# A DLRM tower on one core: projection at the end of its own round, output norms one round on, gathers released at half of the pair products, last reads from two engines

## The chip, the core and the metric

The kernel runs on one core of a Trainium2 chip. The metric is the device time of one execution in microseconds (us), lower is better. The core's engines are PE (TensorE: matmuls and transposes; PEld is its weight load), ACT (ScalarE), DVE (VectorE), POOL (GpSimd, which here only issues gathers) and SP (SyncE, which here only issues transfers). Each walks its own list of instructions in order, and the lists are held together by semaphores alone: what an engine waits for holds up everything that stands behind it on that engine. The kernel is written instruction by instruction, so its source order is each engine's order.

## What is computed

512 samples; each has 26 embedding rows of 64 floats (gathered from tables by `ids`) and 256 dense features.

```
x = layer_norm(dense_t @ Wd.T, gd, bd)                       # 128 per sample
y = layer_norm(einsum('bnd,ed->bne', e, Ws), gs, bs)         # 26 rows of 128
y = layer_norm(einsum('bne,pn->bep', y, Wsi), gsi, bsi)      # 128 rows of 32
T = concatenate([x[:, None, :], swapaxes(y, 1, 2)], axis=1)  # 33 rows of 128
Z = einsum('bnd,bmd->bnm', T, T)                             # pair products
out = layer_norm(Z[:, TRIL_I, TRIL_J] @ Wl.T, gl, bl)        # 528 -> 512
z = out * (arange(512) < 384)
h = maximum(concatenate([z, dense_t]) @ W_top1 + b_top1, 0)  # 512
h = maximum(h @ W_top2 + b_top2, 0)                          # 256
y = h @ W_top3                                               # 1 per sample
```

All of it is float32.

## The kernel before

The samples are cut into 4 chunks of 128 and each chunk into 4 quarters, so there are 16 rounds of 32 samples. A round takes 3 tiles of 128 embedding rows (4 tiles in the first quarter of a chunk). GpSimd gathers a tile with two indirect transfers (L348), so 6 or 8 per round; the gathers of round r wait until the pair products of round r - 2 are done (L336, semaphore `dotted`).

A round on the engines, in the order of the data:

- PE turns the gathered rows (`turn`, L407); ACT copies them to `e_cols` (L621); PE multiplies them with a Gram matrix (`quad`, L426), DVE multiplies and sums (L824, L827), ACT takes the root (`std_n`, L632), DVE the reciprocal and scales the rows to `e_unit` (L850). That is the first inner norm.
- PE mixes the 26 rows of a sample into 32 (`mix`, L415, one weight load for each tile of rows and shape); ACT copies the result in two halves to `f_sb` (L628).
- PE projects both halves to 128 features (`project`, L446, one 128x512 matmul for each half, which the trace lists as two passes); ACT squares them (`y_sq`, L613), DVE sums (`var_p`, L815), ACT takes the root (`std_p`, L636), DVE the reciprocal and scales to `feats` (L837); ACT puts x beside them (L645).
- PE makes the pair products of 32 sample pairs (`dots`, L438, 32 small matmuls); ACT copies them to `z_mine` (L652).

The two stages of the second half run one round late: `project(i-1, 0)` stands in round i between `turn(i)` and `quad(i)`, `project(i-1, 1)` behind `quad(i)`, and `dots(i-1)` at the end of round i, behind `mix(i)`.

Between `mix` and `dots` of some rounds stands other work of PE: the dense layer (L378, rounds 0 to 2), a sum over x (L389, round 0), the weights of the moments (L397, rounds 3 and 4), and the linear layer of a finished chunk (L463, L467: five 128x512 matmuls and one for the moments, rounds 6 and 7, 10 and 11, 14 and 15). For the linear layer the pair products go out to DRAM and come back with pairs on the partitions: SP writes them (L297, L299) and reads them back in six pieces and the moments (L305, L309), all on one semaphore. The weights `wl_sb` of the linear layer are loaded in three parts behind the second, third and fourth gathers (L291), their means are taken by DVE in rounds 2 and 3 (L858), and ACT multiplies its five tiles by their gains, one in round 4 and four in round 5 (L669). The output norm of a chunk (ACT square L684, DVE sum L887, ACT root L688, DVE reciprocal, ACT scale L692, PE `turn_o` L475, ACT save L697) stands in round 8 and in round 12, that of chunk 2 and of the last chunk in the tail. Behind round 15 come the top layers: `top_1` (L482), `top_2` (L545) and `top_3` (L558), for three chunks first (384 columns), then for the last chunk.

The order on PE:

```
def rows_round(i):
    turn(i)
    if i >= 1:
        project(i - 1, 0)
    quad(i)
    if i >= 1:
        project(i - 1, 1)
```

## Time and profile before

| | |
|---|---|
| runs (us) | 226.27, 227.55, 228.28; median 227.55 |
| profiled execution (us) | 225.87, of which span 224.1; mean granted TensorE clock 0.920 |
| busy us (share of span) | PE 159.1 (71%), PEld 97.8 (44%), DVE 100.0 (45%), ACT 92.4 (41%), POOL 102.4 (46%) |
| transfers | 11.70 MB, mean 52 GB/s |
| first `turn` of rounds 0, 1, 15 (us from the span's start) | 17.5, 29.96, 180.85 |
| end of the span (us) | 224.1 |

The span is cut by the first `turn` of each round: what stands ahead of 17.5 us prepares the weights, rounds 0 to 15 follow, and the tail is what comes behind the first `turn` of round 15. No engine is busy all the time: PE, the busiest, has 71%, so the time is set by the chain from engine to engine, round by round, and by PE where its extra work stands in that chain. "Issue" in the chain is time in which an engine waited for nothing that the profile shows.

### The profile page before, as it was taken

How to read it: one execution, taken by the hardware profiler on the slowest of the kernel's cores; microseconds unless marked ns; L12 is line 12 of the kernel's file. 1: busy time of each engine (PE TensorE's matmuls, PEld its weight loads, DVE VectorE, ACT ScalarE, POOL GpSimd, SP SyncE). 2: the span in 40 equal slices, each digit the busy share in tenths (PEclk: the TensorE clock that was granted, in tenths of full speed). 3: DMA queues.
4: the chain of work that ended last, by engine and by line, in shares of the span. 5: the costliest groups of instructions: out<-in, count | busy, mean ns of one | idle time of the engine just before them, and what ended most of it. 6: DMA issues, size and time to landing. Idle time of an engine off the chain costs nothing.

```text
span 224.1 us, 4031 instructions
## 1 busy us (share of the span) xinstructions
PE 159.1 (71%) x1580; PEld 97.8 (44%) x1580; DVE 100.0 (45%) x193; ACT 92.4 (41%) x225; POOL 102.4 (46%) x113
## 2 busy tenths in 40 slices
PE   0693688691969577788357776885577798896986
PEld 0332535441535343445244434454435454663375
DVE  2549228618555716430905464309154736530120
ACT  2612246452246474422363544223635436531143
POOL 3787372757275745675417476755174700000000
PEclk9998599999799999997967999967589999999998
DMA  5615213133001621111106311111063100042000
GB/s 133 227 19 167 59 23 108 23 115 122 15 19 21 161 47 23 21 23 18 23 4 151 50 23 25 26 19 23 3 144 58 23 6 3 0 116 45 0 0 0
DMA packets 19393, 11.70 MB, mean 52 GB/s; under 512 B 14256, under 2 KB 16816, under 8 KB 19376
## 3 DMA queue, kind: packets, MB, share of 16 engines
q1 hardware_dynamic: 16048, 8.05, 13.4%
q0 software_dynamic: 3328, 3.41, 8.5%
q8 instruction: 12, 0.20, 0.3%
q14 instruction: 5, 0.04, 0.1%
HBM read 9.29 MB, written 2.16 MB: 51 GB/s over the span
## 4 chain that ended last, share of the span: by engine, by line
PE 44%; issue 22%; DVE 17%; ACT 8%; DMA 5%; POOL 2%; SPq 2%; DVEq 0%; ACTq 0%
PE proj_ps L446 7%; PE mix_ps L415 7%; PE quad_ps L426 4%; PE dots_ps L438 4%; DVE feats L837 3%; PE o_ps L463 3%; DVE var_p L815 3%; DVE e_prod L824 3%; PE turn_ps L407 2%; PE o_ps L397 2%; POOL e_rows L348 2%; PE turn_ps L463 2%; PE o_ps L378 2%; ACT wl_sb L669 2%; DVE e_unit L850 2%
## 5 line engine op out<-in xcount | busy, mean ns | idle before, releaser
L348 POOL DMA_INDIRECT e_rows<-table_dram,rows_sb x104 | 101.5, 976 | 75.8 <-PE dots_ps L438 42.2
L415 PE MATMUL mix_ps<-mixw_sb,e_unit 128*128 128x192 f32 (+4 forms) x128 | 25.3, 348 | 31.8 <-DVE e_unit L850 16.4
L415 PEld LDWEIGHTS mix_ps<-mixw_sb,e_unit 128*128 128x128 f32 x128 | 22.1, 216 | 44.6 <-DVE e_unit L850 23.3
L824 DVE TENSOR_TENSOR e_prod<-quad_ps,e_rows 128x384 f32<-128x384 f32 (+1 forms) x16 | 9.4, 590 | 70.7 <-issue 40.2
L446 PE MATMUL proj_ps<-f_sb,proj_w 128*128 128x512 f32 x64 | 36.4, 656 | 0.0
L628 ACT COPY f_sb<-mix_ps 64x512 f32<-64x512 f32 x32 | 18.5, 579 | 11.9 <-PE mix_ps L415 7.4
L613 ACT ACTIVATE y_sq<-proj_ps 128x512 f32<-128x512 f32 x32 | 18.8, 588 | 9.1 <-PE proj_ps L446 9.1
L815 DVE TENSOR_REDUCE var_p<-y_sq 128x16 f32<-128x512 f32 x32 | 21.7, 677 | 1.3 <-ACT y_sq L613 1.3
L438 PE MATMUL dots_ps<-feats 128*32 128x33 f32 x1024 | 15.0, 205 | 10.1 <-issue 7.5
L426 PEld LDWEIGHTS quad_ps<-gram,e_cols 128*128 128x128 f32 x104 | 16.1, 225 | 12.3 <-ACT e_cols L621 8.9
L837 DVE TENSOR_TENSOR feats<-proj_ps,rstd_p 128x512 f32<-128x512 f32 x32 | 20.6, 686 | 0.6
L438 PEld LDWEIGHTS dots_ps<-feats 128*32 128x32 f32 x1024 | 12.2, 115 | 19.8 <-issue 15.8
L426 PE MATMUL quad_ps<-gram,e_cols 128*128 128x128 f32 x104 | 17.2, 312 | 1.3 <-issue 0.7
L632 ACT ACTIVATE std_n<-var_n,eps 128x8 f32<-128x8 f32 x16 | 4.8, 300 | 30.4 <-DVE var_n L827 18.2
L652 ACT COPY z_mine<-dots_ps 128x264 f32<-128x264 f32 x16 | 6.0, 377 | 22.7 <-PE dots_ps L438 22.5
L463 PE MATMUL o_ps<-wl_sb,z_pairs 128*128 128x512 f32 x30 | 13.9, 593 | 0.0
L446 PEld LDWEIGHTS proj_ps<-f_sb,proj_w 128*128 128x128 f32 x64 | 11.0, 214 | 0.5 <-issue 0.5
L407 PE MATMUL turn_ps<-small_sb,e_rows 128*128 128x128 f32 x52 | 10.1, 312 | 1.4 <-DMA e_rows<-table_dram,rows_sb 1.2
L636 ACT ACTIVATE std_p<-var_p,eps 128x32 f32<-128x32 f32 x16 | 5.1, 320 | 13.7 <-issue 9.0
L850 DVE TENSOR_TENSOR e_unit<-e_rows,rstd_n 128x384 f32<-128x384 f32 (+1 forms) x16 | 9.5, 596 | 0.5
L827 DVE TENSOR_REDUCE var_n<-e_prod 128x6 f32<-128x384 f32 (+1 forms) x16 | 9.4, 586 | 0.6
L621 ACT COPY e_cols<-turn_ps 128x384 f32<-128x384 f32 (+1 forms) x16 | 8.1, 506 | 3.3 <-PE turn_ps L407 2.7
(124 smaller groups left out, 167.3 us busy)
## 6 DMA issues: line engine op xcount, KB each, us to landing
z_dram<-z_mine SPq DMA_DIRECT2D x4, 512.0 KB
e_rows<-table_dram,rows_sb POOLq DMA_INDIRECT x104
w_sb<-w_dram SPq DMA_DIRECT2D x2, 512.0 KB
wl_sb<-wl_dram SPq DMA_DIRECT2D x2, 512.0 KB
w_sb<-w_dram SPq DMA_DIRECT2D x1, 768.0 KB
z_pairs<-z_dram SPq DMA_DIRECT2D x12, 64.0 KB
dense_sb<-dense_t_dram SPq DMA_DIRECT2D x1, 512.0 KB, 4.7
wl_sb<-wl_dram SPq DMA_DIRECT2D x1, 256.0 KB
```

The costliest lines, as they stand in the source:

```text
L348: pool.indirect_dma_start(out=e_rows[:, chunk, t, D * ab:D * (ab + 1)], out_offset=None, in_=table, in_offset=bass.IndirectOffsetOnAxis(ap ...
L407: mm = pe.transpose(turn_ps[:, P * t:P * (t + 1)], e_rows[:, chunk, t0 + t, :], eye_sb)
L415: mm = pe.matmul(mix_ps[:, PR * at:PR * (at + number)], e_unit[:, t, :], mixw_sb[:, t, lo:lo + number, :].rearrange("k b p -> k (b p)"), s ...
L426: mm = pe.matmul(quad_ps[:, P * t:P * (t + 1)], e_cols[:, q % 2, P * t:P * (t + 1)], gram[:], start=True, stop=True)
L438: mm = pe.matmul(dots_ps[PR * k:PR * (k + 1), (PR + 1) * g:(PR + 1) * (g + 1)], f[:, 2:PR + 2], f[:, 0:PR + 1], start=True, stop=True)
L446: pe.matmul(proj_ps[:, ab, :], proj_w[:], f_sb[:, q % 2, ab, :], start=True, stop=True).then_inc(projected, 1)
L463: pe.matmul(bank[:], pairs_on_rows[:, c, :, :].rearrange("p k g -> p (k g)"), wl_sb[:, c, :], start=(c == 0), stop=False)
L613: act.activation(y_sq[:, QB * ab:QB * (ab + 1), :].rearrange("p b q -> p (b q)"), proj_ps[:, ab, :], ACT.Square).then_inc(sq_ready, 1)
L628: act.copy(f_sb[0:D, q % 2, ab, :], mix_ps[D * ab:D * (ab + 1), :]).then_inc(f_ready, 1)
L815: dve.tensor_reduce(var_p[:, QB * ab:QB * (ab + 1)], y_sq[:, QB * ab:QB * (ab + 1), :], AX.X, ALU.add).then_inc(ssq_ready, 1)
L824: dve.tensor_tensor(e_prod[:, 0:2 * nt, :].rearrange("p a d -> p (a d)"), quad_ps[:, 0:P * nt], e_rows[:, chunk, t0:t0 + nt, :].rearrange( ...
L837: dve.tensor_tensor(feats[:, q % 2, QB * ab:QB * (ab + 1), 2:PR + 2], proj_ps[:, ab, :].rearrange("p (b q) -> p b q", q=PR), rstd_p[:, QB ...
```

## The change

- `project(i, 0)` and `project(i, 1)` stand at the end of round i, behind `mix(i)` and ahead of `dots(i-1)`. On ACT the two squares follow the copies to `f_sb` in the same round. On DVE `var_p` of the round before is the first work of a round, and the reciprocal stands apart.
- Of a chunk's linear layer two matmuls stand between `quad` and `mix`, the rest behind the projections.
- The gathers are released by a new semaphore, `half_dotted`, that the 16th of the 32 pair products raises.
- The output norms of rounds 8 and 12: square, root and scale stand there behind the squares of the round; turning and saving stand in rounds 9 and 13. The square sums on its own (`accum_out`), and the DVE reduction is gone. In the tail DVE scales chunk 2's.
- The weights `wl_sb` are loaded behind the first three gathers, ahead of the rest of `w1`; their means are one round later; the five gains stand together in round 5. The weight product with the owners (`mixw_sb`) is made in four parts. The norm of x stands behind the first `norm_n`, and the sum over x in round 1.
- The last chunk: the sums are written by ACT, and the six reads and the moments are issued by SP (tiles 0, 2, 4 and the moments) and ACT (tiles 1 and 3), with a semaphore for each tile, so that each matmul of the last linear layer waits for its own. One more of the `top_1` groups stands ahead of the last `dots`. The last ReLU of three chunks is shared by ACT and DVE. The PSUM banks are given out anew.

The diff, cut:

```diff
@@ sync
-            sp.wait_ge(gathered[0][0], 32 * tiles_of(0)[1])
+            for q in range(3):
+                sp.wait_ge(gathered[0][q], 32 * tiles_of(q)[1])
+                begin, end = q * KZ // 3, (q + 1) * KZ // 3
+                sp.dma_start(wl_sb[:, begin:end, :], wl[:, begin:end, :]).then_inc(wl_in, 16)
...
+            for piece in LAST_BY_SP:
+                read_piece(sp, last, z_last, piece, z_last_in[piece[0]])
+            sp.wait_ge(s_last_out, 16)
+            read_moments(sp, last, s_last_in)
@@ gpsimd
-                    pool.wait_ge(dotted, i)
+                    pool.wait_ge(half_dotted, i)
@@ tensor
+                    if g == QB // 4 - 1:
+                        mm.then_inc(half_dotted, 1)
                 mm.then_inc(dotted, 1)
...
+                    if is_last(chunk) and c < KZ:
+                        pe.wait_ge(z_last_in[c], 16 * sum(piece[0] == c for piece in PIECES))
...
-            def rows_round(i):
-
+            for i in range(SLOTS - 1):
                 turn(i)
-                if i >= 1:
-                    project(i - 1, 0)
                 quad(i)
-                if i >= 1:
-                    project(i - 1, 1)
-
-            for i in range(SLOTS - 1):
+                if i in (6, 10, 14):
+                    linear(i // 4 - 1, range(0, 2))
+                if i in (7, 11):
+                    linear(i // 4 - 1, range(3, 5))
+                mix(i)
+                project(i, 0)
+                project(i, 1)
                 if i == 1:
-                    pe.wait_ge(xsum_saved, 1)
-                rows_round(i)
-                mix(i)
-                if i == 0:
                     sum_x()
...
                 if i in (6, 10):
-                    linear(i // 4 - 1, range(0, 3))
+                    linear(i // 4 - 1, range(2, 3))
                 if i in (7, 11):
-                    linear(i // 4 - 1, range(3, KZ + 1))
-                if i in (8, 12):
+                    linear(i // 4 - 1, range(KZ, KZ + 1))
+                if i in (9, 13):
                     turn_o(i // 4 - 2)
                 if i == SLOTS - 2:
-                    linear(CHUNKS - 2, range(0, 4))
+                    linear(CHUNKS - 2, range(2, 4))
                 if i >= 1:
                     dots(i - 1)
...
             top_1(0, 0, CHUNKS - 2)
             turn_o(CHUNKS - 2)
             top_1(1, 0, CHUNKS - 2)
+            top_1(2, 0, CHUNKS - 2)
             dots(last)
@@ scalar
             def square_o(chunk):
                 act.wait_ge(o_done, chunk + 1)
-                act.activation(o_sq[:], (o_last_ps if is_last(chunk) else o_ps)[:], ACT.Square).then_inc(osq_done, 1)
+                act.activation(o_sq[:], o_ps[:], ACT.Square, accum_out=o_var[:]).then_inc(osq_done, 1)
...
                 save_cols(i)
                 if i >= 1:
-                    square(i - 1, 0)
+                    root_p(i - 1)
                 root_n(i)
                 if i >= 1:
-                    square(i - 1, 1)
                     place_x(i - 1)
-                    root_p(i - 1)
...
                 save_f(i)
+                square(i, 0)
+                square(i, 1)
...
-                    gain_wl(0, 1)
                 if i == 5:
-                    gain_wl(1, KZ - 1)
+                    gain_wl(0, KZ)
...
                 if i in (8, 12):
+                    square_o(i // 4 - 2)
+                    root_o(i // 4 - 2)
+                    scale_o(i // 4 - 2)
+                if i in (9, 13):
                     save_o(i // 4 - 2)
                 if i >= 1:
                     save_z(i - 1)
...
+            act.wait_ge(z_last_out, 16)
+            for piece in LAST_BY_ACT:
+                read_piece(act, CHUNKS - 1, z_last, piece, z_last_in[piece[0]])
+            relu_1(3, 0, CHUNKS - 1, 0)
@@ vector
+            for i in range(SLOTS):
+                if i >= 1:
+                    variance_p(i - 1, 0)
+                    variance_p(i - 1, 1)
                 variance_n(i)
                 if i >= 1:
-                    variance_p(i - 1, 0)
+                    invert_p(i - 1)
                 norm_n(i)
                 if i >= 1:
-                    variance_p(i - 1, 1)
                     norm_p(i - 1)
+                if i == 0:
+                    norm_x()
...
```

How PE's list stands before, in round 5 (a round with nothing extra): `turn_ps` is the turn, `proj_ps` the two projections of the round before, `quad_ps` and `mix_ps` the quad and the mix of this one, `dots_ps` the pair products of the round before.

```order
L407 MATMUL turn_ps<-small_sb,e_rows 128x128 x3
L446 MATMUL proj_ps<-f_sb,proj_w 128x512
L426 MATMUL quad_ps<-gram,e_cols 128x128 x3
L446 MATMUL proj_ps<-f_sb,proj_w 128x512
L415 MATMUL mix_ps<-mixw_sb,e_unit 128x128
L415 MATMUL mix_ps<-mixw_sb,e_unit 128x192 x2
L415 MATMUL mix_ps<-mixw_sb,e_unit 128x96
L438 MATMUL dots_ps<-feats 32x33 x32
```

The same place after the change, round 5 and the start of round 6 (lines are those of the changed kernel; `o_ps<-wl_sb,z_pairs` is the linear layer).

```order
L424 MATMUL turn_ps<-small_sb,e_rows 128x128 x3
L443 MATMUL quad_ps<-gram,e_cols 128x128 x3
L432 MATMUL mix_ps<-mixw_sb,e_unit 128x128
L432 MATMUL mix_ps<-mixw_sb,e_unit 128x192 x2
L432 MATMUL mix_ps<-mixw_sb,e_unit 128x96
L467 MATMUL proj_ps<-f_sb,proj_w 128x512 x2
L457 MATMUL dots_ps<-feats 32x33 x32
L424 MATMUL turn_ps<-small_sb,e_rows 128x128 x3
L443 MATMUL quad_ps<-gram,e_cols 128x128 x3
L482 MATMUL o_ps<-wl_sb,z_pairs 128x512 x2
L432 MATMUL mix_ps<-mixw_sb,e_unit 128x96
```

Both projections have moved from around the quad to the place between the mix and the pair products; in round 5 nothing stands between quad and mix any more, in round 6 two matmuls of the linear layer do.

ACT's list before, from round 5 to the first copy of round 6 (`e_cols` begins a round, `wl_sb` are the gains, `z_mine` saves the pair products).

```order
L621 COPY e_cols<-turn_ps 128x384
L613 ACTIVATE y_sq<-proj_ps 128x512
L632 ACTIVATE std_n<-var_n,eps 128x8
L613 ACTIVATE y_sq<-proj_ps 128x512
L645 COPY feats<-x_sb 128x16 x2
L636 ACTIVATE std_p<-var_p,eps 128x32
L628 COPY f_sb<-mix_ps 64x512 x2
L669 ACTIVATE wl_sb<-wl_sb,wl_bias,wl_gain 128x512 x4
L652 COPY z_mine<-dots_ps 128x33x8
L621 COPY e_cols<-turn_ps 128x384
```

ACT's list after the change, the same stretch.

```order
L638 COPY e_cols<-turn_ps 128x384
L653 ACTIVATE std_p<-var_p,eps 128x32
L649 ACTIVATE std_n<-var_n,eps 128x8
L662 COPY feats<-x_sb 128x16 x2
L645 COPY f_sb<-mix_ps 64x512 x2
L630 ACTIVATE y_sq<-proj_ps 128x512 x2
L686 ACTIVATE wl_sb<-wl_sb,wl_bias,wl_gain 128x512 x5
L669 COPY z_mine<-dots_ps 128x33x8
L638 COPY e_cols<-turn_ps 128x384
```

The squares have moved behind the copies to `f_sb`, and five gains stand ahead of `z_mine` and the next `e_cols` where four stood.

PE's list in the tail after the change, with the semaphores waited for: two `top_2` products, and then the last linear layer (`o_ps<-wl_sb,z_last`) with its moments.

```order
L562 MATMUL dots_ps<-h_sb,w_sb 128x384 [waits h1_ready]
L562 MATMUL proj_ps<-h_sb,w_sb 128x384
L482 MATMUL o_ps<-wl_sb,z_last 128x512 [waits o_scaled,z_last_in0,moment_ready,wl_ready]
L482 MATMUL o_ps<-wl_sb,z_last 128x512 [waits z_last_in1]
L482 MATMUL o_ps<-wl_sb,z_last 128x512 [waits z_last_in2]
L482 MATMUL o_ps<-wl_sb,z_last 128x512 [waits z_last_in3]
L482 MATMUL o_ps<-wl_sb,z_last 128x512 [waits z_last_in4]
L486 MATMUL o_ps<-moment_w,moment_last 128x512 [waits moments_ready]
```

Before, the first of the five waited for `z_last_moved`, which all six reads and the moments raise, and the others for nothing of their own.

## Rows read from the trace of the kernel before

**Rows 1.** The page, part 4: the chain that ended last, by engine, share of the span.

```profile
PE 44%; issue 22%; DVE 17%; ACT 8%; DMA 5%; POOL 2%; SPq 2%; DVEq 0%; ACTq 0%
```

**Rows 2.** The list of waits: engine, line, releaser: us in total, times, longest us.

```profile
POOL e_rows L348 <- PE dots_ps L438: 42.2, 13, 6.7
DVE wl_mean L858 <- DMA wl_sb<-wl_dram: 5.5, 1, 5.5
```

**Rows 3.** The chain of waits in round 10: start us, us, what.

```profile
126.28 0.94 POOL e_rows L348
...
132.85 2.44 DMA e_rows<-table_dram,rows_sb
135.34 0.55 PE turn_ps L407 x3
```

**Rows 4.** The timeline of round 10: start us, us, engine, line, operation, idle before.

```profile
125.93 0.55 PE L407 MATMUL turn_ps<-small_sb,e_rows 128*128 128x128 f32 x3
...
127.18 0.83 PE L426 MATMUL quad_ps<-gram,e_cols 128*128 128x128 f32 x6
...
130.54 1.36 PE L415 MATMUL mix_ps<-mixw_sb,e_unit 128*128 128x96 f32 x8 [1.67 <-DVE e_unit L850]
...
131.74 2.74 PE L463 MATMUL o_ps<-wl_sb,z_pairs 128*128 128x512 f32 x6
131.86 1.29 DVE L837 TENSOR_TENSOR feats<-proj_ps,rstd_p 128x512 f32<-128x512 f32 x2
131.94 1.19 ACT L628 COPY f_sb<-mix_ps 64x512 f32<-64x512 f32 x2 [0.50 <-PE mix_ps L415]
...
134.41 0.83 PE L438 MATMUL dots_ps<-feats 128*32 128x33 f32 x64
```

**Rows 5.** The timeline: first transposes of rounds 1, 4 and 15.

```profile
29.96 0.49 PE L407 MATMUL turn_ps<-small_sb,e_rows 128*128 128x128 f32 x3
...
61.65 0.65 PE L407 MATMUL turn_ps<-small_sb,e_rows 128*128 128x128 f32 x4
...
180.85 0.55 PE L407 MATMUL turn_ps<-small_sb,e_rows 128*128 128x128 f32 x3
```

**Rows 6.** The timeline, ACT in round 5: four of the five gains.

```profile
78.45 2.22 ACT L669 ACTIVATE wl_sb<-wl_sb,wl_bias,wl_gain 128x512 f32<-128x512 f32 x3
```

**Rows 7.** The timeline of round 12: scaling, turning and saving an output.

```profile
158.80 0.58 ACT L692 ACTIVATE o_unit<-o_ps,o_rstd 128x384 f32<-128x384 f32 x1
159.44 0.90 PE L475 MATMUL o_turn_ps<-small_sb,o_unit 128*128 128x128 f32 x3 [2.82 <-ACT o_unit L692]
160.38 0.81 ACT L697 ACTIVATE o_sb<-o_turn_ps,small_sb 128x128 f32<-128x128 f32 x2 [0.99 <-PE o_turn_ps L475]
```

**Rows 8.** The timeline, mixes of rounds 0, 4 and 12.

```profile
24.40 2.50 PE L415 MATMUL mix_ps<-mixw_sb,e_unit 128*128 128x160 f32 x8 [4.39 <-DVE e_unit L850]
...
67.08 1.19 PE L415 MATMUL mix_ps<-mixw_sb,e_unit 128*128 128x160 f32 x6 [2.07 <-issue]
...
154.17 2.44 PE L415 MATMUL mix_ps<-mixw_sb,e_unit 128*128 128x160 f32 x8 [2.07 <-issue]
```

**Rows 9.** Busy us of each engine in one stretch, and PEclk, the granted clock.

```profile
154.00:156.00 2.00, 1.83 (x6) 1.83 (x7) 1.58 (x4) 0.81 (x2) 0.94 (x1) 0.57 0.17 33
```

**Rows 10.** The timeline of the tail, PE, ACT and the DMA queue of SP.

```profile
194.94 0.77 PE L438 MATMUL dots_ps<-feats 128*32 128x33 f32 x64
...
195.74 0.38 ACT L652 COPY z_mine<-dots_ps 128x264 f32<-128x264 f32 x1 [0.98 <-PE dots_ps L438]
...
199.81 3.40 SPq L305 DMA_DIRECT2D z_last<-z_dram  x6
...
205.68 0.67 PE L463 MATMUL turn_ps<-wl_sb,z_last 128*128 128x512 f32 x1 [1.99 <-DMA moments<-s_dram]
...
211.30 0.60 ACT L684 ACTIVATE o_sq<-turn_ps 128x512 f32<-128x512 f32 x1 [5.54 <-PE turn_ps L467]
...
212.65 0.29 ACT L688 ACTIVATE o_std<-o_var,eps 128x1 f32<-128x1 f32 x1 [0.75 <-DVE o_var L887]
```

More of the change, by code:

```diff
@@ L81 @@
 MOVES = 16 * (len(PIECES) + 1)
+LAST_BY_SP = [piece for piece in PIECES if piece[0] % 2 == 0]
+LAST_BY_ACT = [piece for piece in PIECES if piece[0] % 2 == 1]
 def first_sample(t):
@@ L272, in o_turned_to, with read_piece, read_moments @@
             return o_turn_ps[:, P * j:P * (j + 1)]
+        def read_piece(eng, chunk, pairs_on_rows, piece, semaphore):
+            t, row, band, pair, number = piece
+            eng.dma_start(pairs_on_rows[row:row + number, t, :, :],
+                          z_dram[chunk, band, :, :].rearrange("(k p) (c g) -> (p c) k g", k=4, g=PR)[pair:pair + number, :, :]
+                          ).then_inc(semaphore, 16)
+        def read_moments(eng, chunk, semaphore):
+            eng.dma_start(moments[0:PR, chunk, :, :], s_dram[chunk, :, :].rearrange("(k p) g -> p k g", k=4)
+                          ).then_inc(semaphore, 16)
         @block.sync
@@ L370, in _ @@
             for j in range(KD):
-                mm = pe.matmul(proj_ps[:, 0, :], wd_c[:, j, :], dense_sb[:, j, :], start=(j == 0), stop=(j == KD - 1))
+                mm = pe.matmul(x_ps[:], wd_c[:, j, :], dense_sb[:, j, :], start=(j == 0), stop=(j == KD - 1))
             mm.then_inc(prep_pe, 1)
@@ L388, in sum_x @@
                 pe.wait_ge(x_ready, 1)
-                pe.matmul(xsum_ps, ones[:], x_sb[:], start=True, stop=True).then_inc(xsum_done, 1)
+                pe.matmul(xsum_ps[:], ones[:], x_sb[:], start=True, stop=True).then_inc(xsum_done, 1)
             def weigh_moments(first, number):
@@ L466, in linear @@
                         pe.wait_ge(moments_ready, chunk + 1)
-                        pe.matmul(bank[:], moments_on_rows[:], moment_w[:], start=False, stop=True).then_inc(o_done, 1)
+                        pe.matmul(o_ps[:], moments_on_rows[:], moment_w[:], start=False, stop=True).then_inc(o_done, 1)
             def turn_o(chunk):
@@ L519, in _ @@
             last = SLOTS - 1
-            rows_round(last)
+            turn(last)
+            quad(last)
             linear(CHUNKS - 2, range(4, KZ + 1))
@@ L531, in _ @@
             top_1(1, 0, CHUNKS - 2)
+            top_1(2, 0, CHUNKS - 2)
             dots(last)
             pe.wait_ge(o_saved, CHUNKS - 1)
-            for j in range(2):
+            for j in range(3):
                 top_1(j, CHUNKS - 2, 1).then_inc(h1_done, 1)
-            for j in range(2, H1 // P):
-                top_1(j, 0, CHUNKS - 1).then_inc(h1_done, 1)
+            top_1(3, 0, CHUNKS - 1).then_inc(h1_done, 1)
             def top_2(first, number, turn, part=range(H1 // P)):
@@ L691, in scale_o @@
                 act.wait_ge(orstd_done, chunk + 1)
-                act.activation(o_unit[:], (o_last_ps if is_last(chunk) else o_ps)[:, 0:USED], ACT.Copy, scale=o_rstd[:, 0:1]).then_inc(o_scaled, 1)
+                act.activation(o_unit[:], o_ps[:, 0:USED], ACT.Copy, scale=o_rstd[:, 0:1]).then_inc(o_scaled, 1)
             def save_o(chunk):
@@ L733, in _ @@
             save_cols(last)
-            square(last - 1, 0)
+            root_p(last - 1)
             root_n(last)
-            square(last - 1, 1)
             place_x(last - 1)
-            root_p(last - 1)
+            place_x(last)
+            square_o(CHUNKS - 2)
+            root_o(CHUNKS - 2)
             save_f(last)
-            square_o(CHUNKS - 2)
             save_z(last - 1)
-            place_x(last)
             square(last, 0)
             square(last, 1)
-            root_o(CHUNKS - 2)
-            scale_o(CHUNKS - 2)
             root_p(last)
@@ L770, in _ @@
             save_o(CHUNKS - 1)
-            relu_1(CHUNKS - 1, 1, 1)
-            relu_2(0, CHUNKS - 1, 0)
-            relu_2(CHUNKS - 1, 1, 1)
+            relu_2(0, 0, CHUNKS - 1, 0)
+            for j in range(H1 // P):
+                relu_1(j, CHUNKS - 1, 1, 1)
+            for j in range(H2 // P):
+                relu_2(j, CHUNKS - 1, 1, 1)
             act.wait_ge(top_done, 1)
@@ L831, in norm_p @@
                 wide = [P, QB, PR]
-                dve.wait_ge(stdp_ready, s + 1)
-                dve.reciprocal(rstd_p[:], std_p[:]).then_inc(rstdp_done, 1)
                 dve.wait_ge(rstdp_done, s + 1)
```

163 lines of the change are left out of this document (81 added, 82 removed).

## The prediction

> **What bounds the kernel now.** I read the page first: PE leads the chain that ended last with 44%, but 22% is "issue" [rows 1]. The list of waits names the largest single wait: GpSimd stands 42.2 us for the pair products (`dots`) [rows 2]. I then went round by round. The 16 rounds run from the first transposes (`turn`) at 17.5 us; round 1 starts at 29.96 and round 15 at 180.85, so rounds 1 to 14 take 150.9 us [rows 5]; everything after 180.85 is the tail, 43.2 us.
>
> Round 10 is the pattern (no output norm in it). The gathers for the next round go out when the pair products of the round before have ended: the first starts at 126.28, six follow each other 1.25 to 1.6 us apart, the last starts at 132.85, lands 2.44 us later, and the next `turn` starts at 135.34 [rows 3]. The round is 9.41 us (125.93 to 135.34), and the gathers set it. The compute chain beside it is shorter: mix starts at +4.61, `feats` ends at +7.22, and the pair products (0.7 us before the next `turn` can go) would be over at about +8.0 if the three linear matmuls did not stand ahead of them [rows 4]. So before the change a plain round has over a microsecond of slack on PE, and the slack hides extra matmuls (dense layer, moment weights, linear).
>
> **The change, part by part.**
>
> Projection in its own round. Walk a plain round with the rows of round 10. `turn` to mix start: 4.61; the mix until the copies of `f_sb` start: 131.94, that is +6.01; two copies in 1.19, so the first half is ready at +6.6; then four passes of 512 columns for the two projections. A pass costs 0.43 (six of them take PE from 131.74 to the pair products at 134.41, with a gap of 0.09) [rows 4], so four take 1.72: +8.33. Only now come the pair products, 0.09 + 0.7: the next `turn` at +9.1. `feats` of the round before are ready at about +5.8, but PE's order puts both projections ahead of the products. The chain is now PE's own: mix, copy, project, products. 9.1 is 0.3 less than 9.41, and all that stood between mix and products is no longer hidden.
>
> Gathers at the 16th of 32 products: 0.35 to 0.4 us earlier. The gather chain of 9.4 becomes 9.0, just under 9.1, so it stops binding, except where eight gathers go out (rounds 3, 7, 11): two more at 1.25 give 9.0 + 2.5, less the slightly longer sixth of round 10, 11.3.
>
> Extras on top of 9.1, round by round. The dense matmuls are four passes, 1.7; the sum over x two, 0.9; moment weights six and four, 2.6 and 1.7. A four-tile round has mix start at 67.08 after `turn` at 61.65, that is 5.43 instead of 4.61: 0.8 [rows 5, 8]. Two linear matmuls of rounds 6, 7, 10, 11 and 14 go into the gap between quad and mix and cost nothing there (quad ends at about +2.0 [rows 4], 1.7 of work, mix at 4.6); the third costs 0.9, in round 14 two cost 1.7. The five gains of `wl_sb` now stand in one row in round 5 ahead of the copy of the pair products and the next `e_cols`: 5 x 0.73 [rows 6], so round 6 starts its quad 3.6 late. The output norm, square 0.6, root 0.3, scale 0.6 [rows 7, 10] and DVE's reciprocal between them (0.15 by the idle time around the scale), stands on ACT ahead of the next `e_cols`: 1.6 in rounds 9 and 13, and 0.4 for `turn_o`; of the 1.16 of the three `o_sb` copies [rows 7] I count 0.6 as late for `e_cols` in rounds 10 and 14, since 0.6 of it runs while PE still does the products.
>
> So: round 1 +2.6, 2 +1.7, 3 +2.6, 4 +2.5, 5 0, 6 +4.5, 7 +2.2, 8 +0.8, 9 +2.0, 10 +1.5, 11 +2.2, 12 +0.8, 13 +2.0, 14 +2.3. That is 27.7; with 14 x 9.1 = 127.4 it makes 155.1, against 150.9: **+4.2**. In it are the gains: DVE's wait of 5.5 for `wl_sb` [rows 2] goes, since those loads come one gather earlier, and PE no longer stands 2.82 for `o_unit` ahead of the products, as in round 12 [rows 7]. They are eaten by the passes that lost their cover.
>
> Round 0: the reciprocal over x leaves DVE's way (mix 1.6 earlier), the two projections come in, the sum over x goes out. Between -1.6 and +2; I take **+0.3**, since the mix there runs at half rate in any case [rows 8].
>
> Tail, from `turn` of round 15. Products of round 15 start at +14.1 now [rows 10]. New: both projections end at +8.4, then three `top_1` groups of six passes of 256 columns (1.3 each) and `turn_o` (0.4) stand ahead: +12.8. Gain 1.3. After the products: three short `top_1` (2.0), one of 384 columns (1.9), four `top_2` products of two passes (2.6): the last linear can start at +20.05. Its data: the first read is issued 3.7 after the copy of the products, lands 1.9 to 2.4 later, at +19.9 at most, so PE sets it. Before, all six reads and the moments had to land: linear at +24.8 (205.68) [rows 10]. Linear and moment are 5.4 to 5.6 as before. That is 5.0 in all by the end of linear. The sum of squares inside ACT's square saves the DVE reduction: the root waits 0.75 for it after the square of 211.30 [rows 10]; I take 0.65, between 0 and 0.75, because no row shows an ACT operation that also sums. ReLUs moved into idle stretches: 0.6, between 0 and 0.7. **-6.2**. Reads on the second engine shorten the issue of six reads (3.4) to half [rows 10], and the sum gives nothing for it: the last tile is needed eight passes (3.4) after the first, when even a sixth read from one queue has landed.
>
> At an unchanged clock: 4.2 + 0.3 - 6.2 = -1.7.
>
> **The clock.** In the new order a plain round has, after quad, a gap of 2.6 us in which PE has nothing (+2.0 to +4.6); a projection filled 0.9 of it before. The trace has gaps on both sides. After 1.67 idle the mix takes 1.36 [rows 4]. After 2.07 idle it took 1.36 in round 4 and 2.44 in round 12, with the granted clock 0.57 in the stretch that follows, on its way from 2.4 GHz to the lower of its two levels, 1.2. After 4.39 idle, 2.50 [rows 8, 9]. 2.6 is past the length that already fell once. The Trainium skill (TensorE: Matmul & The Clock Gate, HAM oscillation) ties the fall to idle gaps between bursts that return each time round a loop. The trace agrees for the long gaps and shows more: the same 2.07 both fell and held, so the work around the gap matters, and in the new order it is thin too (transposes and products ahead of the quad). [...]
>
> Nine rounds keep the empty gap (1 to 5, 8, 9, 12, 13); in the others linear fills it. Price of one fall: at least the mix at half rate, 2.44 - 1.36 = 1.1; at most mix and all four projection passes, 1.1 + 1.7 = 2.8. I take 1.1, since the higher level comes back while a projection runs: 9 x 1.1 = **+9.9**. Sum: -1.7 + 9.9 = **+8.2**. The profiled execution took 225.87 (span 224.1); the three runs have a median of 227.55, 1.7 above. 227.55 + 8.2 = 235.7.
>
> **Rivals.** (1) The clock holds through the gap. For it: 2.07 held once, and 3.3 us of matmul work per round stay the same. Against it: 2.6 is longer. Time: 227.55 - 1.7 = 225.9, not slower. It decides as soon as fewer than about two of the nine rounds fall. (2) The fall lasts through both projections, 9 x 2.8 = 25.2: 227.55 - 1.7 + 25.2 = 251. For it: in round 12 the lower level lasted past the mix [rows 8, 9]; against it: four passes in a row are the densest work of the round.
>
> **How the numbers follow.** Chances: forecast 0.57, (1) 0.28, (2) 0.15. The forecast's own range is 230 to 242 (a price of 0.5 to 1.8 per fall). 8 times in 10: 224 to 243, which leaves out most of (2) and the low end of (1). A measurement of this kernel tells 1% from no change. Faster by over 1% (under 225.3): 0.13, nearly half of (1), by an error of a microsecond in the walk; within 1%: 0.18, the rest of (1) and a few hundredths of the forecast; slower: 0.69.
>
> **What would show it.** `turn` to `turn` of rounds 5, 9 and 13: 9.1 plus about 1 if the price is right; the granted clock low in most of rounds 1 to 5, 8, 9, 12, 13 and full in 6, 10, 14; mix at about 2.4 in those rounds. Round 6's quad 3.6 late behind `wl_sb`. GpSimd's wait for the products small in plain rounds, `turn` waiting for a gather in 7 and 11 only. `turn` of round 15 to the end: 37 instead of 43.2. Wrong: if mixes stay at 1.36, rival (1); if round 1 or 2 is under 9.5, PE's walk is wrong, and with it the +4.2.

## The result, and the profile after

The changed kernel took 281.75 us (median of 10 runs, 280.23 to 285.23), the kernel before 228.42 beside it: a ratio of 1.238 (95% interval 1.2315 to 1.2445). Forecast were 235.7 and a range of 224 to 243. The direction was right, the size was not: +53 instead of +8. Times here and below are medians of all executions of a run; the ratios and their intervals leave out the executions that came out slow, and where a run had such executions a difference is taken from the ratios.

The page of the changed kernel (span; busy time; granted TensorE clock in 40 slices, in tenths; the chain that ended last):

```profile
span 278.0 us, 4054 instructions
...
PE 192.9 (69%) x1586; PEld 115.3 (41%) x1586; DVE 99.9 (36%) x194; ACT 91.9 (33%) x227; POOL 100.0 (36%) x113
...
PEclk9995779577595866799856557995557577999999
...
PE 58%; issue 22%; ACT 9%; DVE 5%; another core or an unknown queue 3%; DMA 1%; SPq 0%; ACTq 0%; DVEq 0%
```

PE is busy 33.8 us longer with almost the same instructions (1586 against 1580), because many rows now run at the lower clock (the projections are busy 50.9 us instead of 36.4, the mixes 32.4 instead of 25.3); the mean granted clock fell from 0.920 to 0.771. The chain is now 58% PE, against 44% [rows 1]. GpSimd's wait for the pair products, 42.2 before [rows 2], is the first row of the list of waits again:

```profile
POOL e_rows L365 <- PE dots_ps L457: 101.2, 13, 13.3
```

Cut at the first transposes of rounds 1 and 15 as before [rows 5], the time went here: round 1 starts at 31.68 and round 15 at 240.49, so rounds 1 to 14 take 208.8 instead of 150.9, against 155.1 in the walk and 165 with the price of the clock. The tail is 37.5 instead of 43.2, against 37 forecast. The miss lies in the rounds: 43.8 us of it in rounds 1 to 14 and 2.9 in round 0.

Round 5, which has no extra matmul, in the timeline (start, duration, engine, line, operation, idle before). It stands beside the plain round of [rows 3, 4]:

```profile
94.31 0.77 PE L457 MATMUL dots_ps<-feats 128*32 128x33 f32 x64
...
95.01 0.55 PE L424 MATMUL turn_ps<-small_sb,e_rows 128*128 128x128 f32 x3
95.09 0.94 POOL L365 DMA_INDIRECT e_rows<-table_dram,rows_sb  x1 [9.57 <-PE dots_ps L457]
...
96.43 0.38 ACT L669 COPY z_mine<-dots_ps 128x264 f32<-128x264 f32 x1 [1.33 <-PE dots_ps L457]
...
97.15 0.48 ACT L638 COPY e_cols<-turn_ps 128x384 f32<-128x384 f32 x1 [0.34 <-remote]
...
97.68 0.94 PE L443 MATMUL quad_ps<-gram,e_cols 128*128 128x128 f32 x6 [2.12 <-issue]
...
101.01 2.45 PE L432 MATMUL mix_ps<-mixw_sb,e_unit 128*128 128x128 f32 x8 [2.40 <-DVE e_unit L875]
...
103.50 1.18 ACT L645 COPY f_sb<-mix_ps 64x512 f32<-64x512 f32 x2 [3.13 <-issue]
...
104.22 3.75 PE L467 MATMUL proj_ps<-f_sb,proj_w 128*128 128x512 f32 x4 [0.76 <-ACT f_sb L645]
...
107.90 1.11 PE L457 MATMUL dots_ps<-feats 128*32 128x33 f32 x64
...
108.94 0.48 PE L424 MATMUL turn_ps<-small_sb,e_rows 128*128 128x128 f32 x1
```

From `turn` at 95.01 to the next at 108.94 it takes 13.93, and three things differ from the walk, which said 9.1:

- The copy of the pair products starts 1.42 after `turn`, and `e_cols` at +2.14, so the quad stands at +2.67. In [rows 4] it stood at +1.25.
- The mix, 1.36 in [rows 4], takes 2.45.
- The four projection passes take 3.75 (94 hundredths each, where [rows 4] has 0.43 to 0.46), and the pair products 1.11 instead of 0.83.

The granted clock of the same round (busy us of PE, PEld, DVE, ACT, POOL with counts, then the clock, the DMA share and GB/s):

```profile
95.00:97.60 2.60, 0.56 (x11) 0.31 (x3) 0.00 (x0) 0.93 (x4) 1.90 (x3) 1.00 0.08 13
97.60:101.00 3.40, 0.94 (x6) 0.75 (x6) 2.17 (x6) 0.78 (x5) 2.79 (x3) 0.78 0.67 188
101.00:104.20 3.20, 2.45 (x8) 2.22 (x9) 2.37 (x5) 0.68 (x2) 0.97 (x2) 0.50 0.61 97
104.20:108.00 3.80, 3.78 (x12) 1.26 (x15) 0.69 (x1) 1.08 (x2) 0.00 (x0) 0.50 0.17 27
```

It starts the round at 1.00 and keeps that through the first gap, ahead of the quad, and through the quad. It falls in the second gap, between quad and mix (0.97 in 98.6 to 99.6, 0.50 in 99.6 to 100.6), and is 0.50 (1.2 GHz) for the whole of mix and projections.

The first difference was in no part of the forecast. The chain of waits says what `z_mine` waited for:

```profile
94.38 2.02 PE dots_ps L457 x60
```

The pair products, handed to PE between 94.31 and 95.0, end at 96.41. The gather that their first half released starts at 95.09, so the second half is not over then. In that time no data moves at all; the DMA part of the page for 94.9 to 96.7:

```profile
DMA packets 0, 0.00 MB, mean 0 GB/s; under 512 B 0, under 2 KB 0, under 8 KB 0
```

### The profile page after: what moved, and what is told of

Its sections match the earlier page's. It is cut to its first block, busy times and chain, and to the rows that moved or that the text cites. A ratio compares the mean times of both kernels' runs of the same rounds, so it can differ in the third digit from the quotient of the medians.

```text
span 278.0 us, 4054 instructions
## 1 busy us (share of the span) xinstructions
PE 192.9 (69%) x1586; PEld 115.3 (41%) x1586; DVE 99.9 (36%) x194; ACT 91.9 (33%) x227; POOL 100.0 (36%) x113
## 4 chain that ended last, share of the span: by engine, by line
PE 58%; issue 22%; ACT 9%; DVE 5%; another core or an unknown queue 3%; DMA 1%; SPq 0%; ACTq 0%; DVEq 0%
PE proj_ps L467 18%; PE mix_ps L432 10%; PE o_ps L482 6%; PE quad_ps L443 5%; ACT f_sb L645 3%; PE dots_ps L457 3%; PE o_ps L414 2%; PE o_turn_ps L395 2%; ACT y_sq L630 2%; PE o_ps L395 1%; DVE e_unit L875 1%; ACT e_cols L638 1%; DVE e_prod L847 1%; DVE var_n L850 1%
## 5 line engine op out<-in xcount | busy, mean ns | idle before, releaser
L365 POOL DMA_INDIRECT e_rows<-table_dram,rows_sb x104 | 99.1, 953 | 133.6 <-PE dots_ps L457 101.2
L467 PE MATMUL proj_ps<-f_sb,proj_w 128*128 128x512 f32 x64 | 50.9, 940 | 14.0 <-ACT f_sb L645 10.1
L432 PE MATMUL mix_ps<-mixw_sb,e_unit 128*128 128x192 f32 (+4 forms) x128 | 32.4, 419 | 28.3 <-DVE e_unit L875 14.4
L432 PEld LDWEIGHTS mix_ps<-mixw_sb,e_unit 128*128 128x128 f32 x128 | 29.0, 273 | 36.1 <-DVE e_unit L875 18.5
L443 PE MATMUL quad_ps<-gram,e_cols 128*128 128x128 f32 x104 | 19.9, 343 | 32.6 <-ACT e_cols L638 17.6
L467 PEld LDWEIGHTS proj_ps<-f_sb,proj_w 128*128 128x128 f32 x64 | 16.3, 282 | 30.8 <-issue 28.4
L482 PE MATMUL o_ps<-wl_sb,z_pairs 128*128 128x512 f32 x30 | 17.6, 710 | 0.0
L457 PE MATMUL dots_ps<-feats 128*32 128x33 f32 x1024 | 13.8, 212 | 0.0
L912 DVE RECIPROCAL o_rstd<-o_std 128x1 f32<-128x1 f32 x4 | 0.6, 162 | 23.4 <-ACT o_std L704 23.4
```

The source lines that it names most:

```text
L365: pool.indirect_dma_start(out=e_rows[:, chunk, t, D * ab:D * (ab + 1)], out_offset=None, in_=table, in_offset=bass.IndirectOffsetOnAxis(ap ...
L432: mm = pe.matmul(mix_ps[:, PR * at:PR * (at + number)], e_unit[:, t, :], mixw_sb[:, t, lo:lo + number, :].rearrange("k b p -> k (b p)"), s ...
L443: mm = pe.matmul(quad_ps[:, P * t:P * (t + 1)], e_cols[:, q % 2, P * t:P * (t + 1)], gram[:], start=True, stop=True)
L457: mm = pe.matmul(dots_ps[PR * k:PR * (k + 1), (PR + 1) * g:(PR + 1) * (g + 1)], f[:, 2:PR + 2], f[:, 0:PR + 1], start=True, stop=True)
L467: pe.matmul(proj_ps[:, ab, :], proj_w[:], f_sb[:, q % 2, ab, :], start=True, stop=True).then_inc(projected, 1)
L482: pe.matmul(o_ps[:], pairs_on_rows[:, c, :, :].rearrange("p k g -> p (k g)"), wl_sb[:, c, :], start=(c == 0), stop=False)
```

## The experiments

All are single kernels, timed beside the kernel before on the same chip. Two theories at first. A: a gather that starts beside the pair products holds them up, and the longer gaps then bring the clock down. B: the new place of the projections does it all.

**1. The changed kernel, gathers released by the end of the products.**

```diff
-                    pool.wait_ge(half_dotted, i)
+                    pool.wait_ge(dotted, i)
```

> The changed kernel with one part undone: the gathers wait for the end of the pair products again. In the trace of the changed kernel the copy of the pair products starts 1.4 to 2.1 us after the next turn (0.11 before the change) and e_cols 2.1 to 2.9 (0.6 before) in rounds 2 to 14, yet 0.6 to 0.7 in rounds 1 and 15, where no gather is released in the middle of the products. Theory A: a gather that starts while the pair products still run holds up the signal of their end. Then e_cols is back at +0.6 to +0.7 in every round; 13 rounds win about 1.5 each, 262 if the clock stays low as it is, 236 to 240 if the shorter gap also brings the clock back. Theory B: the lateness comes from PE having nothing behind the turn any more, since the projections have moved; then e_cols stays at +2.1 or more and the time at 278 to 285.

253.89 us (ratio 1.104, 1.096 to 1.112): 28 of the 53 us are gone, and the time lies between the two that theory A allowed. Round 5 of this kernel:

```profile
88.67 0.55 PE L424 MATMUL turn_ps<-small_sb,e_rows 128*128 128x128 f32 x3
...
89.25 0.48 ACT L638 COPY e_cols<-turn_ps 128x384 f32<-128x384 f32 x1
...
93.12 1.46 PE L432 MATMUL mix_ps<-mixw_sb,e_unit 128*128 128x128 f32 x8 [2.40 <-issue]
...
95.34 3.75 PE L467 MATMUL proj_ps<-f_sb,proj_w 128*128 128x512 f32 x4 [0.76 <-issue]
...
99.02 1.11 PE L457 MATMUL dots_ps<-feats 128*32 128x33 f32 x64
```

`e_cols` stands at +0.58 again and mix at +4.45 (4.61 in the walk). B falls for the lateness. But the clock came back in part only: here the mix is at full rate (1.46) and the projections behind it still take 3.75. In the timeline they take 3.42 to 3.78 in round 0 and in exactly the nine rounds that the forecast named (1 to 5, 8, 9, 12, 13), and 1.96 in the others; mixes are at half rate in six of the nine.

**2. The changed kernel with filler, and 3. filler and release by the end.** Five matmuls into columns that nobody reads, between quad and mix of rounds 2 to 5, 8, 9, 12 and 13:

```diff
                 quad(i)
+                if i in (2, 3, 4, 5, 8, 9, 12, 13):
+                    fill(5)
```

> The changed kernel with five idle-filling matmuls (128 x 248, into columns that nobody reads) between quad and mix in the eight rounds 2 to 5, 8, 9, 12 and 13, which have no linear matmul there. The early release of the gathers stays. Theory A with the clock: the gap of 2.4 to 3.1 ahead of the mix, and the other of 2.1 ahead of the quad, hold the clock down; with one of the two filled, mixes go from about 2.5 to about 1.4 and the four projection passes from 3.7 towards 1.7 to 2.0 in those rounds: 8 times 2 to 3, so 257 to 266. If the gap ahead of the quad alone is enough to keep the clock low, mixes stay at 2.5 and the time is 281 to 290.

> Both: gathers released by the end of the products, and five filling matmuls between quad and mix in those eight rounds. Theory A with the clock: neither gap is left, mixes take 1.4 and projections 1.7 nearly everywhere, and the time comes near the 226 that the prediction gives at an unchanged clock: 224 to 232. Theory B: the late e_cols remains, 255 to 270.

Filler alone: 269.64 (1.175, 1.161 to 1.188), a little above the 257 to 266 expected and by the ratios 14 less than the changed kernel. Filler and late release: 239.24 (1.030, 1.020 to 1.039), by the ratios 17 less than without filler, though PE does more. Round 5 of the second, from its profiled execution (242.19):

```profile
80.94 0.94 PE L443 MATMUL quad_ps<-gram,e_cols 128*128 128x128 f32 x6 [0.57 <-ACT e_cols L644]
...
81.71 2.26 PE L507 MATMUL dots_ps<-x_sb,ones 128*128 128x248 f32 x10
...
84.28 1.33 PE L432 MATMUL mix_ps<-mixw_sb,e_unit 128*128 128x128 f32 x8 [0.31 <-issue]
...
85.65 1.19 ACT L651 COPY f_sb<-mix_ps 64x512 f32<-64x512 f32 x2 [2.02 <-issue]
...
86.37 1.95 PE L467 MATMUL proj_ps<-f_sb,proj_w 128*128 128x512 f32 x4 [0.76 <-issue]
```

Quad to copy of `f_sb`: the filler (2.26) lies in the gap, the mix starts at +4.45 as without it and takes 1.33, the projections 1.95 instead of 3.75. They stay at 1.95 or 1.96 in seven of the eight filled rounds. So work in the gap, with nothing else changed, keeps the clock. The expected 224 to 232 was missed. In that execution rounds 0 to 14 lie 18 us above the walk at an unchanged clock. Of these 8.4 are in rounds that the filler doesn't reach or not wholly: rounds 0 and 1 have projections of 3.78 and 3.50, round 13 of 3.75. The rest is mainly 0.9 to 2.4 each in rounds 5, 7 to 9, 11 and 12; in 8 and 12, which follow on eight gathers, the quad takes 2.08 instead of 1.16, and the granted clock is 0.53 and 0.64 over the first 2.5 us or so.

**4. The kernel before with the early release alone.**

```diff
-                    pool.wait_ge(dotted, i)
+                    pool.wait_ge(half_dotted, i)
```

> The kernel before with one part of the change alone: the gathers released by the 16th of the 32 pair products. Theory A: e_cols goes from +0.6 to about +2.1 in rounds 2 to 14 here too; the gathers gain 0.35, but quad and mix come up to 1.5 late: 236 to 250. Theory B (PE has a projection behind the turn here): e_cols stays at +0.6, gather-bound rounds win 0.35: 223 to 228.

261.46 (1.129, 1.120 to 1.138): the early release costs 30 us by the ratio in the old order, as it costs 28 in the new one. `z_mine` starts at +1.4 to +2.2 in rounds 2 to 14, `e_cols` at +2.2 to +2.9. It was more than the 236 to 250 of theory A, since the clock fell here too (0.83 to 0.87 in the four executions).

**5, 6, 7. Still earlier releases, in the kernel before.** By the 4th product; by DVE's signal that the features are ready; by DVE's signal that the rows are normed:

```diff
+                    if g == 0:
+                        mm.then_inc(half_dotted, 1)
...
+                    pool.wait_ge(y_ready, 2 * i)
...
+                    pool.wait_ge(unit_ready, i + 1)
```

> The kernel before with the gathers released by the 4th of the 32 pair products instead of the 16th. With the 16th the copy of the products came 1.4 to 2.2 us after the next turn (0.1 before), e_cols 2.2 to 2.9 (0.6 before). Theory A1: the first gather, when it starts while PE works, holds PE or its signals for a fixed time of about 1.3 us from its start; released 0.3 us earlier, the lateness shrinks by as much: copy at +1.1 to +1.9, time 250 to 259. Theory A2: only the coincidence of the gather's start with the end of the products does harm, since both signals leave PE 0.35 us apart; released 0.65 us ahead of the end, the end comes on time: copy at +0.1, 224 to 230.

> The kernel before with the gathers released by DVE's signal that the features are ready, on which the pair products wait too, so that the first gather starts together with the first products or, where other matmuls stand ahead of them, some us earlier. Theory A1 (the start of a gather holds PE whoever releases it): in plain rounds the products end about 1 us late, 235 to 255. Theory A3 (the signal that PE itself sends to GpSimd in the middle of its products is what does the harm): nothing is late, gather-bound rounds win 0.8 or more, 218 to 226.

> The kernel before with the gathers released still earlier, by DVE's signal that the rows are normed (e_unit), 4.6 us after turn and while PE starts the mix. Theory A1: the hold falls into the mix (1.4 long), so mix ends up to 1.3 late in every round, but the gathers never bind: 222 to 235. Theory A3: nothing is late and no round is bound by its gathers; plain rounds 8.0 to 8.4 instead of 9.4: 214 to 222.

337.65, 321.26 and 297.98 (ratios 1.473, 1.402, 1.301). All three expectations were far off. It is no fixed hold at the start of the first gather, no coincidence of two signals, and not PE's own signal to GpSimd: the more gathers lie beside the products, the worse (one in run 4, four in the round of run 7 below, all six in run 5). With the release by the 4th product, end of round 4:

```profile
97.35 0.76 PE L439 MATMUL dots_ps<-feats 128*32 128x33 f32 x60
...
97.92 0.94 POOL L349 DMA_INDIRECT e_rows<-table_dram,rows_sb  x1 [13.24 <-PE dots_ps L439]
...
104.41 0.94 POOL L349 DMA_INDIRECT e_rows<-table_dram,rows_sb  x1 [0.30 <-issue]
105.15 0.38 ACT L655 COPY z_mine<-dots_ps 128x264 f32<-128x264 f32 x1 [6.30 <-remote]
```

The first gather starts at 97.92, the sixth at 104.41, and the products of 97.35 are over only at 105.15: at most 28 products in 7.2 us, 0.26 each or more, where 32 take 0.77 without a gather (0.024 each). With the release at the normed rows PE's own list shows it, end of round 5:

```profile
102.43 0.87 PE L438 MATMUL dots_ps<-feats 128*32 128x33 f32 x43 [1.36 <-issue]
...
104.18 0.34 PE L438 MATMUL dots_ps<-feats 128*32 128x33 f32 x4 [0.89 <-issue]
...
105.61 0.33 PE L438 MATMUL dots_ps<-feats 128*32 128x33 f32 x4 [1.09 <-issue]
...
107.04 0.33 PE L438 MATMUL dots_ps<-feats 128*32 128x33 f32 x4 [1.10 <-issue]
...
108.88 0.38 ACT L652 COPY z_mine<-dots_ps 128x264 f32<-128x264 f32 x1 [3.76 <-PE dots_ps L438]
```

Of the 64 passes (two for each product) 43 are taken up at once; then they come four at a time or fewer, fours 1.43 apart, until the last eight go together at 108.47, 1.3 after the row of the last gather ends (107.16). The copy waits until 108.88: 6.45 for the 32, 0.20 each. So the products crawl while gathers are issued, and the next `turn`, the quad and all behind it wait. In run 6 the copy starts 1.4 to 2.0 after the row of the last gather has ended, in rounds of six gathers and of eight.

**This was in the trace of before.** Round 7 issues eight gathers, and its last one still ran when the products came:

```profile
98.97 0.57 PE L438 MATMUL dots_ps<-feats 128*32 128x33 f32 x41
99.67 0.94 POOL L348 DMA_INDIRECT e_rows<-table_dram,rows_sb  x1 [0.30 <-issue]
...
100.54 0.26 PE L438 MATMUL dots_ps<-feats 128*32 128x33 f32 x4 [1.00 <-issue]
...
101.25 0.19 PE L438 MATMUL dots_ps<-feats 128*32 128x33 f32 x1 [0.45 <-issue]
...
101.96 0.39 PE L438 MATMUL dots_ps<-feats 128*32 128x33 f32 x18 [0.52 <-issue]
```

41 passes, then 4, 1 and 18 with pauses: 3.4 us from 98.97 to 102.3 for what takes 0.77. The forecast let the gathers alone set rounds of eight (11.3 for round 7). The length of the round does not give the hold away: in run 11 below, where the products come behind the gathers, rounds 7 and 11 take 12.13 and 11.95, against 12.03 and 11.83 before. The pieces do.

**9, 10. Is it the products?** (8 stands below.) Sixteen more matmuls of 32 x 33, of constant operands, between the second projection and the mix of the kernel before, in four column groups or in one:

```diff
+                if 2 <= i < 14:
+                    tiny(16)
                 mix(i)
```

> The kernel before with 16 more matmuls of the shape of the pair products (32 x 33, the four 32-wide column groups in turn, of constant operands, into columns that nobody reads) in the gap between the second projection and the mix in rounds 2 to 13, where gathers are always under way. With no gather the real products take 0.024 us each, so 16 take 0.4 and vanish in the gap of 1.67. With the gathers released by the 4th product, 28 products took 7.46 us beside the gathers, 0.27 each. Theory I (beside a gather PE gets its instructions slowly, whatever they are; long matmuls hide that, short ones don't): 16 take about 4.3, mix comes 2.6 late, 12 rounds lose 1.5 to 2.6: 245 to 262. Theory S (it lies in what the products read or when DVE and ACT wrote it): 225 to 232.

> The same with all 16 in one column group. Theory I: as slow as in four groups, 245 to 262. Theory T (it is the change between the column groups that gathers disturb): 225 to 232 here, while the run in four groups is slow.

234.32 and 234.70 (1.036, 1.027 to 1.045; 1.030, 1.018 to 1.041). Both miss the 245 to 262 of theory I, and the executions of run 9 (231.0 to 236.3) overlap with those of the kernel before (225.4 to 231.8); it is the rows that show the hold. Round 2 with four groups:

```profile
40.74 0.46 PE L488 MATMUL dots_ps<-x_sb,ones 128*32 128x33 f32 x32
...
42.60 1.36 PE L415 MATMUL mix_ps<-mixw_sb,e_unit 128*128 128x96 f32 x8 [1.41 <-DVE e_unit L857]
...
44.46 0.94 POOL L348 DMA_INDIRECT e_rows<-table_dram,rows_sb  x1 [0.30 <-issue]
...
46.87 0.58 ACT L635 COPY f_sb<-mix_ps 64x512 f32<-64x512 f32 x1 [3.37 <-remote]
```

The mix is listed at 42.60, and its copy starts 4.27 later, where [rows 4] has 1.40: the sixteen, listed as 0.46, by this estimate really took from 40.74 to about 45.5, which is 42.60 + 4.27 - 1.40; that makes 4.7 us, 0.30 each. One group is no better (copy at +8.98 after `turn`, +9.00 with four). So neither the operands nor the column groups matter: these short matmuls are slow beside gathers. Long ones aren't: the filler above, ten passes of 248 columns, ran in 2.26 beside gathers with the mix on time. But 32 passes in 4.7 are 0.15 a pass, less than the 0.23 of a pass of the filler, so a limit on the passes that PE takes up would not show in the filler.

The 0.30 is not a steady pace either. 45.5 is where the last of the six gathers ends (44.46 + 0.94). Round 7 has eight, the last of which ends at 104.04, and there the copy comes 2.8 later behind `turn`:

```profile
103.10 0.94 POOL L348 DMA_INDIRECT e_rows<-table_dram,rows_sb  x1 [0.30 <-issue]
...
105.47 1.19 ACT L635 COPY f_sb<-mix_ps 64x512 f32<-64x512 f32 x2 [6.30 <-remote]
```

In eleven of the twelve rounds of run 9 the copy starts 1.3 to 1.8 after the row of the last gather ends, about the length of a mix. So the hold ends with the gathers here, and the time for each matmul is that hold shared out. It is not the whole rule: in run 5 the copy of the products starts 1.0 to 1.8 ahead of that end in the rounds of eight gathers.

The whole time of runs 9 and 10 rose by 7 to 8 only, because in that order `f_sb` is not needed before the next round; the expectation had put 1.5 to 2.6 a round into the time, and it came to 0.6 to 0.7.

**8, 11, 12. What is the rest of the change worth?** Run 12 undoes two parts only, the projections' place (with the squares and sums that follow them) and the early release:

```diff
                 turn(i)
+                if i >= 1:
+                    project(i - 1, 0)
                 quad(i)
+                if i >= 1:
+                    project(i - 1, 1)
...
                 mix(i)
-                project(i, 0)
-                project(i, 1)
...
-                    pool.wait_ge(half_dotted, i)
+                    pool.wait_ge(dotted, i)
```

> The changed kernel with exactly two of its parts undone: projections one round late around the quad again (with the squares and sums that follow them), and gathers released by the end of the products. What is left: the earlier loads and the gains in one row, the output norm one round on, two linear matmuls in the gap, the tail. The mixture with these parts and further moves of its own took 0.92 of the time before. If the two undone parts are all that made the change slow, the rest is a gain: the tail's 6 us, up to 5.5 from the loads and some from the matmuls in the gap, 212 to 222. If the mixture's gain came from its own moves (dense and moment matmuls in the gap, gains and output norm ahead of the copies), 222 to 231.

215.40 (0.939, 0.929 to 0.948), as expected: all the rest is a gain of 14 us. Run 1 differs from it in the projections' place alone, which thus costs 38 us (ratio 0.939 to 1.104). Run 8 has besides the means of `wl_sb` a round earlier, the dense and four moment matmuls in the gap between quad and mix, three of the gains and the output norm's square and root ahead of the copies to `f_sb`, and one gain in round 4:

```diff
+                if i < 3:
+                    top_dense(i + 1)
+                if i == 3:
+                    weigh_moments(0, 2)
...
                 mix(i)
```

> A mixture: projections where they were before the change (one round late, around the quad), gathers released by the end of the products, and from the change the earlier loads of the linear weights, the turning of the output norm one round on and the whole tail; the dense, moment and first linear matmuls stand in the gap between quad and mix; three gains stand ahead of the copies to f_sb in round 5. If the prediction's tail (6 us less) holds and the clock stays where it was before, 214 to 222; if the tail gives nothing, 224 to 230.

210.90 (0.920, 0.914 to 0.926), below the 214 to 222 expected. Run 11 takes from it the stall in the rounds of eight gathers, by putting matmuls and filler ahead of the products there:

```diff
+                if i == 3:
+                    fill(6)
+                if i in (7, 11):
+                    fill(4)
...
                 if i >= 1:
                     dots(i - 1)
```

> The mixture that took 210.9, with PE kept busy in the three rounds of eight gathers (3, 7 and 11): there the linear and moment matmuls go back behind the mix, followed by six or four filling matmuls, so that the pair products come after the gathers instead of crawling beside them. If the products cost nothing extra once the gathers are over and the clock is then full in rounds 4, 8 and 12 (their mixes took 1.7 to 2.3 us longer after turn than that of round 5): 206 to 209.5. If the gathers' end sets the next turn anyway and the clock falls elsewhere: 209.5 to 213.

207.16 (0.910, 0.900 to 0.920), as expected. The rounds of eight gathers are as long as in run 8 (within 0.3), but rounds 4, 8 and 12, which follow on them, take 9.24, 9.46 and 9.46 instead of 10.83, 10.10 and 10.82 in run 8. The two intervals overlap, so that run 11 beats run 8 is likely and not shown; both beat the kernel before.

## Why the prediction was wrong, and where it was right

**The early release (wrong, and the larger part: 28 of the 46 us missed).** The step was "Gathers at the 16th of 32 products: 0.35 to 0.4 us earlier", with no price. Its price is 1.3 us of held products in 13 rounds, a quad 1.4 late in each, and the clock that falls in the longer gap; runs 1 and 4 measure 28 and 30. The step did not ask what PE does while the released gather is issued. The answer was to be had in round 7 before, whose products come in pieces beside the last gather.

**The price of the clock (mis-sized, nearly all of the other 18).** The nine rounds were named rightly. The price of one fall was taken as 1.1, the mix alone, because "the higher level comes back while a projection runs". No row shows that, and it doesn't: in run 1 the projections take 3.42 to 3.75 in all of the nine, up to 1.8 more than the 1.96 of the other rounds, and the mix 1.1 more in six. The sum over x of round 1 (1.92 instead of 1.02) and four moment passes of round 4 (3.08 instead of 1.91) are slow too. The nine rounds lie 3.2 in the mean above the walk at an unchanged clock, where 1.1 was put. In the changed kernel round 11 falls as well. With 2.8 each, rival 2 gave 251; run 1, which is the change without the early release, took 253.89. Rival 2 was the right mechanism, at a chance of 0.15, and neither rival held the early release.

[rows 4] shows a mix at full rate behind a gap of 1.67, and no return of the clock. The rows that spoke for 2.8 were [rows 8, 9], where the lower level lasted past the mix of 154.17. The timeline of before goes on with a projection that is still slow 8 us later, in round 13:

```profile
162.00 1.92 PE L446 MATMUL proj_ps<-f_sb,proj_w 128*128 128x512 f32 x2
```

At full rate one takes 1.02, and the granted clock is 0.50 in all of 156.0 to 163.5. The Trainium skill (TensorE: Matmul & The Clock Gate, HAM oscillation) ties the fall to idle gaps that return each time round a loop; the trace agrees, the filler of 2.26 in the gap brings the projections from 3.75 to 1.95.

**The walk (right where nothing held it).** Round 5 of runs 1 and 3: `turn` to mix 4.45 (4.61 forecast), copies at +5.95 and +5.82 (6.01), projections at +6.67 and +6.54 (6.6); products in run 3 at +8.43 (8.33). The round itself takes 10.56 in run 3 (9.1 forecast): `turn` waits for the last gather, since with the release put back the gather chain did not stop binding. Of the gain of 0.3 a round that the walk gave to the projections' new place, nothing came: by runs 1 and 12 the place costs 38 us, and the nine rounds of the clock alone lie 29 above the walk in run 1.

**Extras.** The five gains in one row made round 6's quad 2.7 late (+3.93 against +1.25), 3.6 were forecast. Round 0 took 15.6 (16.05 to 31.68) instead of 12.4, +3.2 where +0.3 was forecast: its projections ran at half rate too (3.78).

**The tail (right, nearly term by term).** PE, ACT and the queues from `turn` of round 15:

```profile
240.49 0.55 PE L424 MATMUL turn_ps<-small_sb,e_rows 128*128 128x128 f32 x3
...
253.21 0.77 PE L457 MATMUL dots_ps<-feats 128*32 128x33 f32 x64
...
257.62 1.46 SPq L281 DMA_DIRECT2D z_last<-z_dram  x3
257.62 1.81 ACTq L281 DMA_DIRECT2D z_last<-z_dram  x3
...
260.54 4.45 PE L482 MATMUL o_ps<-wl_sb,z_last 128*128 128x512 f32 x10
...
266.08 0.60 ACT L700 ACTIVATE o_sq<-o_ps 128x512 f32<-128x512 f32 x1 [4.10 <-PE o_ps L486]
...
266.80 0.29 ACT L704 ACTIVATE o_std<-o_var,eps 128x1 f32<-128x1 f32 x1
```

The products start at +12.7 (12.8 forecast, 14.1 before [rows 10]), the last linear at +20.05 (20.05 forecast, 24.8 before), behind reads from two queues that issue in 1.46 and 1.81 instead of 3.40 in one. The root starts 0.72 after the square instead of 1.35, a gain of 0.63 (0.65 forecast). In all 37.5 (37.0 forecast).

**What stays open.** By which path the issue of a gather slows short matmuls on PE. No packet moved while the products of round 4 were held, which speaks against the transfers; operands and column groups are excluded by runs 9 and 10. The Trainium skill (SBUF — State Buffer, SBUF: two separate sides) says that on the engines' side of SBUF PE waits for no other engine; here PE's short matmuls do wait beside GpSimd (28 of them 7.2 us in run 5, where they take 0.7 alone), so it is either another path than that or an exception; no run here tells them apart. Whether it goes by the number of instructions or by their length was not tried either, nor why the hold ends with the gathers in runs 6 and 9 and ahead of them in the rounds of eight in run 5.

## What to carry to other kernels

An earlier release is not free because its consumer is idle: ask what runs on the other engines while the released work is issued, and look in the trace for places where the two already meet (a group of equal instructions that comes in pieces with "issue" between them). A lower clock is priced over everything until the next row that is seen at full rate, not over the first row behind the gap. And a change of many parts is best taken apart: here two parts cost about 68 us (ratio 0.939 to 1.238) and hid a gain of 14 in the others.

## What was not expected of the hardware

- Matmuls of 32 x 33 took 0.20 (run 7) to 0.30 us each (run 9, an estimate) beside gathers that GpSimd issues, and 0.024 otherwise, and in most rounds of these runs they were through only when the last gather had been issued; ten passes of 248 columns ran in 2.26 beside gathers with the mix behind them on time. The listed start and length of PE's rows hide it: the products of round 4 end by their row at 95.08, and by the signal that ACT waited for at 96.41.
- Ten filling matmul passes in a gap of 2.4 us, in eight rounds, make a kernel 17 us faster (ratio 1.104 to 1.030), because four projection passes behind it take 1.95 instead of 3.75.
